# Norm squares taken from GpSimd to ScalarE and VectorE, and the beta add to accumulating DMAs, in an attention and feed-forward kernel

## The chip, the cores and the metric

The kernel runs on the 8 cores of one Trainium2 chip. Each core works on its own two sequences and never talks to another. The metric is device microseconds of the slowest core. On the engines: PE is TensorE (matmuls), DVE is VectorE, ACT is ScalarE, POOL is GpSimd, SP is SyncE, which only issues DMAs here.

## The reference

Sixteen sequences of 2048 tokens with 1024 features pass through a layer norm, 16-head causal attention with output projection, a second norm (with gamma and beta) around `x + attention`, and a gated feed-forward block behind a third norm:

```python
def _layernorm(x, axis=-1, eps=1e-5):
    ...
    return (x - m) / jnp.sqrt(v + eps)
...
        scores = jnp.where(causal, scores / jnp.sqrt(jnp.float32(E)), jnp.float32(-jnp.inf))
        attn = jax.nn.softmax(scores, axis=-1)
        out = jnp.einsum('bhst,bhte->bhse', attn, v)
        heads = out.transpose(0, 2, 1, 3).reshape(B, S, H * E)
        y = x + heads @ Wo
        ...
        y = (y - mu) * jax.lax.rsqrt(var + LN_EPS) * gamma + beta
...
        h = jax.nn.silu(gate) * up
        return jnp.einsum('bsh,dh->bsd', h, wd)
...
    x = x + _L0_attn_ref(_layernorm(x, axis=-1), ...)
    x = x + _L0_ffn_ref(_layernorm(x, axis=-1), ...)
```

(In `_L0_attn_ref` the argument `x` is the normed x.)

## The kernel before

Each core has 4096 rows of x, in 8 chunks of 512 tokens (chunks 0 to 3 are one sequence, 4 to 7 the other), each of 4 row tiles of 128. So there are 32 row tiles, t = 0 to 31.

**Attention stage.** For chunk g, PE steps through 8 head pairs and the key tiles below the diagonal (4 in chunks 0 and 4, 16 in chunks 3 and 7). It works in duos of two steps: scores of both (line 482), then a portion of the fill work, then values (L502) and sums (L515) of the duo before. ACT turns scores into probabilities `pb` (`Exp`, L882). On the last four key tiles of a pair DVE multiplies `pb` by the causal mask (L760), and PE waits for that before values. When a pair is done DVE copies it out as `an` (L745).

**Fill work** is all other matmul work: `q`, `k`, `v` projections of the next heads or the next chunk, the output projection `w`, transposes `t`, softmax broadcasts `b`, and the norm groups `nq`, `nk`. It stands in one list, `FILL`, written by hand, and `portions` spreads the list over the duos by their width. Each group fills one of two PSUM banks, `fbank[f % 2]`; group f+2 can start only when group f's bank has been read out (`emptied`). Who reads it out is in `on_act`: ACT (L842) for `q`, `k`, `v` in the prologue and chunks 0, 1, 4, 5 (and `v` in 2 and 6), DVE (L619, L621, L624) in chunks 2, 3, 6, 7. The semaphores `fea` and `fed` count this.

**Norm squares.** The kernel bounds the softmax maximum by the norms of q and k. Every `q` and `k` group, once in `qb` or `kb`, is squared by POOL into `sqb[:, i % 4, :]` (L935, 128 in all), four groups make one `nq` or `nk` matmul (L453).

**The output norm of row tile t.** The two `w` groups of t are added to x on DVE into `yb` (L644) with statistics (L577, L584). Then come `ln3_a` (L675, times gamma) and, one or two fill groups later, `ln3_x` (L683), which adds `yb` scaled to `xr[t % 3]`. `xr` must hold x + beta by then: POOL adds beta to it (L941) as soon as the second L644 of t is done, and `ln3_x` waits for it on semaphore `xb`. `ln2_s`, `ln2_z` (L700) make the input of the feed-forward block from it. ACT computes the inverse deviations in between (L813, L815), in its own order among the exps. Layer norm of later chunks of x runs on DVE too (L603).

All engines take their instructions strictly in the order written. In the code each engine has a function `after(g, kind, i)`, run when the fill group ends, so the list `FILL` sets the order on all engines at once.

**Feed-forward stage.** From 1082 us on: 8 chunks of 24 hidden tiles; PE runs gate (L545), up (L551) and down (L566) matmuls back to back, ACT the `Silu`, DVE the product. The `b` and `w` groups of chunk 7, and the output norm of tiles 28 to 31, run in its first chunk (`TAIL_DVE`). The feed-forward weights are loaded by POOL's DMA queue, with a cast from int32 to bf16, from chunk 7 on.

**POOL** issues the weight DMAs at the start, then the 128 squares and 32 beta adds, and from chunk 7 on the feed-forward weight DMAs between them.

Of the kernel before, what the change touches and what calls it, by code (L numbers as in the profile page):

```python
# [13 lines left out]
ALU = AluOpType  # L14
# [11 lines left out]
NPB = 4  # L26

# [33 lines left out]
rln r1 zd st3 r3 xb vs vx st2 r2 z2d tev gmm umm silu hm dmm oadd""".split()  # L61
# [151 lines left out]
def build_program():  # L213
# [122 lines left out]
    with ExitStack() as stack:  # L336
# [44 lines left out]

        @block.tensor
        def _(pe):
# [27 lines left out]
            def fill(g, kind, i, lo, hi):  # L411
# [38 lines left out]
                elif kind in ("nq", "nk"):  # L450
                    pe.wait_ge(S.sq, 4 * norm_no(chunk_of(g, kind, i), kind, i) + 4)
                    for j in range(4):
                        last = pe.matmul(bank[32 * j:32 * j + 32, :], heads32, sqb[:, j, :], start=True,  # L453
                                         stop=True, tile_position=(0, 32 * j), skip_group_check=True)
# [117 lines left out]
        def _(v):  # L572
# [39 lines left out]
            def evac(g, kind, i):  # L612
# [193 lines left out]
        def _(a):  # L806
# [23 lines left out]
            def evac(g, kind, i):  # L830
# [3 lines left out]
                c = chunk_of(g, kind, i)  # L834
                if kind == "q":
# [68 lines left out]
        def _(g_):  # L904
# [18 lines left out]
            def after(g, kind, i):  # L923
                if here(g, kind, i) and kind in ("q", "k"):
                    j = seq_of(chunk_of(g, kind, i), kind, i)
                    if j >= 4:
                        g_.wait_ge(S.fmm, GROUP_NO[NORMS[j // 4 - 1][1]])
                    f = GROUP_NO[g, kind, i]
                    if on_act(g, kind):
                        g_.wait_ge(S.fea, EMPTIED[f][1])  # L930
                    else:
                        g_.wait_ge(S.fed, EMPTIED[f][0])
                    c = chunk_of(g, kind, i)
                    src = qb[:, qent(c, i), :] if kind == "q" else kb[:, kent(c // 4, c % 4, i), :]
                    g_.tensor_tensor(sqb[:, i % 4, :], src, src, ALU.mult).then_inc(S.sq, 1)  # L935
                if normed(g) and kind == "w" and i % 2:
# [207 lines left out]
```

## Time and profile before

| | |
|---|---|
| median of 3 runs | 2106.58 us (2102.86 to 2150.33) |
| profiled execution, its own time | 2103.54 us |
| its span on the slowest core (core 1) | 2101.9 us |
| spans of the 8 cores | 2097.0 to 2101.9 us |
| PE busy | 1923.7 us, 92% |
| DVE busy | 828.3 us, 39% |
| ACT busy | 838.4 us, 40% |
| POOL busy | 283.4 us, 13% |
| mean granted TensorE clock | 0.983 (core 1) |

The span counts from the first to the last instruction. A share of busy time is an average over two stages: the attention stage ends at 1085 us, the feed-forward stage takes the rest.

### The profile page before, as it was taken

How to read it: one execution, taken by the hardware profiler on the slowest of the kernel's cores; microseconds unless marked ns; L12 is line 12 of the kernel's file. 1: busy time of each engine (PE TensorE's matmuls, PEld its weight loads, DVE VectorE, ACT ScalarE, POOL GpSimd, SP SyncE). 2: the span in 40 equal slices, each digit the busy share in tenths (PEclk: the TensorE clock that was granted, in tenths of full speed). 3: DMA queues.
4: the chain of work that ended last, by engine and by line, in shares of the span. 5: the costliest groups of instructions: out<-in, count | busy, mean ns of one | idle time of the engine just before them, and what ended most of it. 6: DMA issues, size and time to landing. Idle time of an engine off the chain costs nothing.

```text
span 2101.9 us, 47745 instructions; the slowest of 8 cores (2097.0 to 2101.9 us)
## 1 busy us (share of the span) xinstructions
PE 1923.7 (92%) x18592; PEld 837.3 (40%) x18592; DVE 828.3 (39%) x1393; ACT 838.4 (40%) x1177; POOL 283.4 (13%) x270
## 2 busy tenths in 40 slices
PE   4899888898887988888789999999999999999999
PEld 2444333333333433333234444444444444444444
DVE  3346647445567573643556312122121211212211
ACT  1466676786635757678763111010110101011010
POOL 5121213112122121321422000000000000000000
PEclk9999999999999999999899999999999999999999
DMA  9611202102103030152972520202002020110201
GB/s 195 116 32 48 87 22 72 62 12 69 65 22 117 27 112 12 52 120 44 165 157 73 119 70 6 95 1 68 33 27 74 6 95 1 56 45 6 85 1 51
DMA packets 61991, 132.47 MB, mean 63 GB/s; under 512 B 6864, under 2 KB 23504, under 8 KB 61776
## 3 DMA queue, kind: packets, MB, share of 16 engines
q1 hardware_dynamic: 46512, 101.80, 14.8%
q0 software_dynamic: 15264, 27.62, 8.6%
q8 instruction: 156, 2.56, 0.5%
q14 instruction: 59, 0.48, 0.1%
HBM read 115.07 MB, written 41.94 MB: 75 GB/s over the span
## 4 chain that ended last, share of the span: by engine, by line
PE 77%; issue 7%; ACT 7%; DVE 6%; DMA 2%; POOL 1%; ACTq 0%; DVEq 0%; SPq 0%; POOLq 0%
PE p L405 17%; PE s L545 16%; PE s L551 16%; PE p L566 16%; PE s L482 6%; ACT pb L882 5%; PE p L502 4%; PE p L515 2%; DVE small L577 1%; DMA wv_s<-wv 1%; DVE yb L644 1%; DVE pb L760 1%; DVE an L745 1%; DVE yb L675 1%; PE p L465 1%
## 5 line engine op out<-in xcount | busy, mean ns | idle before, releaser
L882 ACT ACTIVATE pb<-s,small 128x1024 bf16<-128x1024 f32 (+3 forms) x640 | 593.6, 985 | 208.4 <-PE s L482 206.8
L894 ACT ACTIVATE sg<-s 128x512 f32<-128x512 f32 x192 | 115.0, 599 | 832.2 <-PE s L545 832.1
L545 PE MATMUL s<-z2t,fw 128*128 128x512 bf16 x1536 | 364.5, 380 | 0.0
L551 PE MATMUL s<-z2t,fw 128*128 128x512 bf16 x1536 | 363.0, 379 | 0.0
L566 PE MATMUL p<-fw,hb 128*128 128x512 bf16 x1536 | 332.8, 379 | 0.0
L786 DVE TENSOR_TENSOR hb<-sg,s 128x512 bf16<-128x512 f32 x192 | 132.1, 688 | 495.2 <-PE s L551 475.8
L482 PE MATMUL s<-qb,kb 64*128 64x512 bf16 (+3 forms) x1280 | 199.1, 357 | 62.5 <-ACT pb L882 57.8
L545 PEld LDWEIGHTS s<-z2t,fw 128*128 128x128 bf16 x1536 | 150.0, 98 | 182.9 <-issue 4.3
L551 PEld LDWEIGHTS s<-z2t,fw 128*128 128x128 bf16 x1536 | 150.4, 98 | 181.6 <-issue 0.8
L566 PEld LDWEIGHTS p<-fw,hb 128*128 128x128 bf16 x1536 | 150.3, 98 | 181.2
L502 PE MATMUL p<-pb,vb 128*32 128x512 bf16 (+3 forms) x2560 | 180.6, 355 | 36.9 <-DVE pb L760 22.9
L800 DVE SCALAR_TENSOR_TENSOR xr<-p,xr 128x512 f32<-128x512 f32 x64 | 44.3, 692 | 271.2 <-PE p L566 271.2
L405 PE MATMUL p<-wv_s,zt 128*32 128x512 bf16 x2048 | 128.3, 384 | 19.3 <-ACT vb L842 9.3
L405 PE MATMUL p<-zt,wk_s 128*32 128x512 bf16 x2048 | 132.5, 393 | 10.8 <-DVE yb L644 3.6
L482 PEld LDWEIGHTS s<-qb,kb 64*128 64x128 bf16 x1280 | 54.8, 94 | 213.1 <-issue 209.9
L405 PE MATMUL p<-wo_s,an 128*32 128x512 bf16 x2048 | 130.2, 386 | 4.6 <-ACT qb L842 2.3
L405 PE MATMUL p<-zt,wq_s 128*32 128x512 bf16 x2048 | 132.1, 398 | 2.4 <-DVE yb L644 1.5
L515 PE MATMUL p<-pb,cb_s 128*32 128x512 bf16 (+3 forms) x1280 | 120.4, 354 | 8.1 <-ACT inv L870 8.1
L941 POOL TENSOR_TENSOR xr<-xr,bet 128x1024 f32<-128x1024 f32 x32 | 75.5, 2360 | 349.1 <-DVE yb L644 349.1
L502 PEld LDWEIGHTS p<-pb,vb 128*32 128x32 bf16 x2560 | 71.1, 97 | 114.8 <-issue 60.7
L935 POOL TENSOR_TENSOR sqb<-qb 128x512 bf16<-128x512 bf16 x64 | 81.0, 1278 | 252.7 <-ACT qb L842 131.1
L935 POOL TENSOR_TENSOR sqb<-kb 128x512 bf16<-128x512 bf16 x64 | 69.8, 1093 | 207.3 <-DVE kb L621 90.7
(64 smaller groups left out, 1224.0 us busy)
## 6 DMA issues: line engine op xcount, KB each, us to landing
xr<-x SPq DMA_DIRECT2D x67, 512.0 KB, 3.8
x<-xr SPq DMA_DIRECT2D x32, 512.0 KB, 2.8
o<-xr SPq DMA_DIRECT2D x32, 512.0 KB, 2.7
xin<-x SPq DMA_DIRECT2D x29, 512.0 KB, 3.8
z<-z2b SPq DMA_DIRECT2D x32, 256.0 KB, 2.2
zi<-z SPq DMA_DIRECT2D x128, 64.0 KB, 3.1
fw<-wg POOLq DMA_DIRECT2D x24, 256.0 KB, 13.5
fw<-wu POOLq DMA_DIRECT2D x24, 256.0 KB, 16.4
```

The source lines that it names most:

```text
L405: last = pe.matmul(bank[r, :], w_of(dc)[:, r], rhs_of(dc), start=(dc == 0), stop=(dc == 7), tile_position=(0, 32 * j), skip_group_check=True)
L482: last = pe.matmul(spair[step % 2][:, h, 0:w], kb[r, ke, c:c + 128], qb[r, qe, off:off + w], start=True, stop=True, tile_position=(64 * h, ...
L502: pe.matmul(p4[r, off:off + w], vb[:, ve, hc:hc + 32], pb[t % NPB][:, j // 2, 0:w], start=(tau == 0), stop=end, tile_position=(0, 32 * j), ...
L515: last = pe.matmul(p5[32 * j:32 * j + 32, off:off + w], onesw(pr), pb[(t + k) % NPB][:, h, 0:w], start=(pr == 0 and tau == 0), stop=(pr == ...
L545: last = pe.matmul(gbank[hc % 2], wg[hc][:, 128 * dc:128 * dc + 128], z2t[c % 2][:, dc, :], start=(dc == 0), stop=(dc == 7))
L551: last = pe.matmul(ubank[hc % 2], wu[hc][:, 128 * dc:128 * dc + 128], z2t[c % 2][:, dc, :], start=(dc == 0), stop=(dc == 7))
L566: last = pe.matmul(dbank[j % 2][:], hb[hc][:, 128 * t:128 * t + 128], wd[hc][:, 512 * half:512 * half + 512], start=(hc == 0), stop=(hc == ...
L786: v.tensor_tensor(hb[hc][:], sg[hc % 2][:], ubank[hc % 2], ALU.mult).then_inc(S.hm, 1)
L882: a.activation(pb[step % NPB][:, :, 0:w], spair[step % 2][:, :, 0:w], ACT.Exp, bias=bias[g % 2][:, pr:pr + 1], scale=0.125).then_inc(S.ex, 1)
L894: a.activation(sg[hc % 2][:], gbank[hc % 2], ACT.Silu, scale=1.0 / 127.0).then_inc(S.silu, 1)
L935: g_.tensor_tensor(sqb[:, i % 4, :], src, src, ALU.mult).then_inc(S.sq, 1)
L941: g_.tensor_tensor(xr[t % 3][:], xr[t % 3][:], bet[:], ALU.add).then_inc(S.xb, 1)
```

## The change

The squares leave POOL. Where ACT reads the bank out, it first squares it from PSUM into `sqb`, then copies it. Where DVE does, it copies first, waits for its own copy, and squares the bf16 result. `sqb` becomes a ring of five slots, for which `odd` (a small scratch tile) moves onto the bytes of `inv`. The beta add of tiles 0 to 23 becomes a DMA on POOL's queue from `bet` to `xr` that adds into its destination, issued at the same place as the add before; that of tiles 24 to 31 becomes a DVE `tensor_tensor` just ahead of `ln3_a`. POOL has only DMAs left to issue, and in the tail does not wait for the `w` groups of chunk 7 one by one.

```diff
+NBETA = 24
...
-    sqb = at("sqb", [128, 4, 512], BF16, 211968)
-
-    odd = at("odd", [128, 256], F32, 216064)
+    sqb = at("sqb", [128, 5, 512], BF16, 211968)
+
+    odd = at("odd", [128, 256], F32, 210944)
...
+        def squares_free(eng, c, kind, i):
+
+            j = seq_of(c, kind, i)
+            if j >= 5:
+                eng.wait_ge(S.fmm, GROUP_NO[NORMS[(j - 5) // 4][1]])
...
-                pe.wait_ge(S.sq, 4 * norm_no(chunk_of(g, kind, i), kind, i) + 4)
+                first = 4 * norm_no(chunk_of(g, kind, i), kind, i)
+                pe.wait_ge(S.sq, first + 4)
...
-                if kind == "q":
-                    v.tensor_copy(qb[:, qent(c, i), :], bank[:]).then_inc(S.fed, 1)
-                elif kind == "k":
-                    v.tensor_copy(kb[:, kent(c // 4, c % 4, i), :], bank[:]).then_inc(S.fed, 1)
+                if kind in ("q", "k"):
+                    dst = qb[:, qent(c, i), :] if kind == "q" else kb[:, kent(c // 4, c % 4, i), :]
+                    v.tensor_copy(dst, bank[:]).then_inc(S.fed, 1)
+                    squares_free(v, c, kind, i)
+                    v.wait_ge(S.fed, EMPTIED[f][0])
+                    v.tensor_tensor(sqb[:, seq_of(c, kind, i) % 5, :], dst, dst, ALU.mult).then_inc(S.sq, 1)
...
+                if t >= NBETA:
+                    v.tensor_tensor(xr[t % 3][:], xr[t % 3][:], bet[:], ALU.add).then_inc(S.xbv, 1)
                 v.wait_ge(S.st3, t + 1)
...
-                v.wait_ge(S.xb, t + 1)
+                if t < NBETA:
+                    v.wait_ge(S.xb, 16 * (t + 1))
+                else:
+                    v.wait_ge(S.xbv, t + 1 - NBETA)
...
+                if kind in ("q", "k"):
+                    squares_free(a, c, kind, i)
+                    a.activation(sqb[:, seq_of(c, kind, i) % 5, :], bank[:], ACT.Square).then_inc(S.sq, 1)
...
-                    g_.tensor_tensor(sqb[:, i % 4, :], src, src, ALU.mult).then_inc(S.sq, 1)
...
-                    g_.tensor_tensor(xr[t % 3][:], xr[t % 3][:], bet[:], ALU.add).then_inc(S.xb, 1)
...
+                        if normed(g) and kind == "w" and i % 2 and 4 * (g - 1) + i // 2 < NBETA:
+                            t = 4 * (g - 1) + i // 2
+                            if t == 0:
+                                g_.wait_ge(S.d_gb, 32)
+                            g_.wait_ge(S.fed, EMPTIED[GROUP_NO[g, kind, i]][0])
+                            g_.dma_start(xr[t % 3][:], bet[:], accum_op=ALU.add).then_inc(S.xb, 16)
...
-            for i in range(8):
-                after(NCH, "w", i)
```

How this stands in the engines' orders, at three places. Line numbers shift with the change: on ACT 842 becomes 860 (and the new square is 852), 813, 815 and 882 become 828, 830 and 900; on DVE 644, 675, 683, 745 and 760 become 654, 687, 698, 760 and 775.

ACT in chunk 1, around the read-out of a `k` group. Before:

```order
L882 ACTIVATE pb_61<-s,small 128x1024
L882 ACTIVATE pb_62<-s,small 128x1024
L842 ACTIVATE kb<-p 128x512
L813 ACTIVATE small<-small,cf_s 128x1
L815 ACTIVATE small<-small 128x1
L882 ACTIVATE pb_63<-s,small 128x1024
```

and with the change:

```order
L900 ACTIVATE pb_61<-s,small 128x1024
L900 ACTIVATE pb_62<-s,small 128x1024
L852 ACTIVATE sqb<-p 128x512
L860 ACTIVATE kb<-p 128x512
L828 ACTIVATE small<-small,cf_s 128x1
L830 ACTIVATE small<-small 128x1
```

A square now stands ahead of every copy of a `q` or `k` group on ACT, 72 in all, 16 in each of chunks 0, 1, 4, 5 and 8 in the prologue.

DVE in chunk 2, between the last statistics of row tile 5 and its `ln3_x`. Before:

```order
L584 BN_AGGR small<-small 128x2
L619 CAST qb<-p 128x512
L675 SCALAR_TENSOR_TENSOR yb<-yb,small,gam 128x1024
L619 CAST qb<-p 128x512
L683 SCALAR_TENSOR_TENSOR xr_57<-yb,small,xr_57 128x1024
```

and with the change:

```order
L592 BN_AGGR small<-small 128x2
L628 CAST qb<-p 128x512
L631 TENSOR_TENSOR sqb<-qb 128x512
L687 SCALAR_TENSOR_TENSOR yb<-yb,small,gam 128x1024
L628 CAST qb<-p 128x512
L631 TENSOR_TENSOR sqb<-qb 128x512
L698 SCALAR_TENSOR_TENSOR xr_57<-yb,small,xr_57 128x1024
```

DVE has 56 such squares, 16 in each of chunks 2, 3 and 6 and 8 in chunk 7.

DVE in chunk 7, row tile 24. Before:

```order
L760 TENSOR_TENSOR pb_64<-pb_64,cb_s 128x2x128
L675 SCALAR_TENSOR_TENSOR yb<-yb,small,gam 128x1024
L683 SCALAR_TENSOR_TENSOR xr_56<-yb,small,xr_56 128x1024
L745 CAST an<-p 128x512
```

and with the change:

```order
L775 TENSOR_TENSOR pb_64<-pb_64,cb_s 128x2x128
L685 TENSOR_TENSOR xr_56<-xr_56,bet 128x1024
L687 SCALAR_TENSOR_TENSOR yb<-yb,small,gam 128x1024
L698 SCALAR_TENSOR_TENSOR xr_56<-yb,small,xr_56 128x1024
L760 CAST an<-p 128x512
```

The beta add has come into DVE's line, 4 times in chunk 7 and 4 times in the first feed-forward chunk.

## Rows read from the trace of the kernel before

**Rows 1.** Windows, core 1: us, busy PE, PEld, DVE, ACT, POOL, clock, DMA; chunks 0, 1, 3, 4, feed-forward
```profile
61.10:137.10 76.00, 68.07 (x1172) 32.01 (x1176) 30.90 (x74) 41.04 (x68) 17.63 (x17) 1.00 0.37 72
137.10:250.10 113.00, 100.47 (x1604) 43.16 (x1592) 73.87 (x130) 75.49 (x113) 25.53 (x19) 0.98 0.21 67
...
393.70:570.80 177.10, 153.95 (x2212) 60.80 (x2212) 88.18 (x156) 132.56 (x159) 34.21 (x23) 0.97 0.13 43
570.80:673.00 102.20, 81.63 (x1324) 37.24 (x1328) 70.29 (x126) 41.72 (x78) 25.59 (x18) 0.95 0.23 74
...
1192.00:2101.90 909.90, 906.08 (x4199) 410.55 (x4196) 189.52 (x258) 100.63 (x168) 0.00 (x0) 1.00 0.13 43
```

**Rows 2.** Waits of PE in chunks 0 to 7: us in total, times, longest
```profile
PE s L482 <- ACT pb L882: 57.8, 126, 2.4
PE p L502 <- DVE pb L760: 22.9, 19, 4.6
PE p L502 <- DVE an L745: 13.6, 12, 3.2
...
PE p L405 <- ACT kb L842: 3.5, 5, 1.3
...
PE p L453 <- POOL sqb L935: 2.2, 2, 1.7
```

**Rows 3.** The page's costliest groups: POOL's two kinds of work
```profile
L941 POOL TENSOR_TENSOR xr<-xr,bet 128x1024 f32<-128x1024 f32 x32 | 75.5, 2360 | 349.1 <-DVE yb L644 349.1
L935 POOL TENSOR_TENSOR sqb<-qb 128x512 bf16<-128x512 bf16 x64 | 81.0, 1278 | 252.7 <-ACT qb L842 131.1
```

**Rows 4.** Single lines of DVE: count, duration in ns min/median/max, first and last start
```profile
L760 DVE TENSOR_TENSOR pb<-pb,cb_s x256: 266/285/1629, 62.8 to 1081.5; 128x256 bf16<-128x256 bf16 x128
L603 DVE TENSOR_SCALAR zb<-xin,small x29: 794/814/1989, 13.7 to 822.5; 128x1024 bf16<-128x1024 f32 x29
L675 DVE SCALAR_TENSOR_TENSOR yb<-yb,small,gam x32: 1260/1274/2382, 189.2 to 1154.1; 128x1024 f32<-128x1024 f32 x32
L700 DVE TENSOR_SCALAR z2b<-xr,small x32: 796/812/2391, 202.6 to 1170.2; 128x1024 bf16<-128x1024 f32 x32
```

**Rows 5.** Timelines of POOL, DVE and PE near 772 us: start, duration, idle before
```profile
769.62 2.36 POOL L941 TENSOR_TENSOR xr<-xr,bet 128x1024 f32<-128x1024 f32 x1 [4.84 <-DVE yb L644]
770.55 1.98 DVE L603 TENSOR_SCALAR zb<-xin,small 128x1024 bf16<-128x1024 f32 x1
772.45 0.68 DVE L745 CAST an<-p 128x512 bf16<-128x512 f32 x1
773.28 0.61 PE L502 MATMUL p<-pb,vb 128*32 128x512 bf16 x8 [1.81 <-DVE an L745]
```

**Rows 6.** Timeline of DVE: second L644 and L683 of row tiles 0 and 23
```profile
187.28 0.75 DVE L644 SCALAR_TENSOR_TENSOR yb<-xr,small,p 128x512 f32<-128x512 f32 x1
...
192.80 1.27 DVE L683 SCALAR_TENSOR_TENSOR xr<-yb,small,xr 128x1024 f32<-128x1024 f32 x1
...
906.59 0.75 DVE L644 SCALAR_TENSOR_TENSOR yb<-xr,small,p 128x512 f32<-128x512 f32 x1
...
912.44 1.28 DVE L683 SCALAR_TENSOR_TENSOR xr<-yb,small,xr 128x1024 f32<-128x1024 f32 x1
```

**Rows 7.** The page's DMA issues (median us to landing)
```profile
xr<-x SPq DMA_DIRECT2D x67, 512.0 KB, 3.8
x<-xr SPq DMA_DIRECT2D x32, 512.0 KB, 2.8
```

**Rows 8.** L949 on POOL's queue at 1152.6 us, first DMA of a burst: issue, landing
```profile
L949 POOL DMA_DIRECT2D fw<-wd x1: 573/573/573, 1152.6 to 1152.6; - x1
...
DMA to landing us min/median/max: 5.0/5.0/5.0
```

**Rows 9.** Timeline of ACT in chunk 1: read-outs and the exps behind them
```profile
149.17 0.60 ACT L842 ACTIVATE kb<-p 128x512 bf16<-128x512 f32 x1
150.02 2.12 ACT L882 ACTIVATE pb<-s,small 128x1024 bf16<-128x1024 f32 x2 [0.25 <-PE s L482]
...
160.73 0.60 ACT L842 ACTIVATE kb<-p 128x512 bf16<-128x512 f32 x1
```

**Rows 10.** Groups by line: ScalarE's table loads in the tail
```profile
L894 ACT ACT_TABLE_LOAD x6 | 7.7, 1283 | 3.2 <-PE s L545 3.2
```

**Rows 11.** Line 913 on POOL, 13.0 to 14.7 us: duration of the issue in ns
```profile
L913 POOL DMA_DIRECT2D wq_s<-wq x4: 533/536/997, 12.6 to 14.6; - x4
```

More of the change, by code:

```diff
@@ L60 @@
 d_wd0 d_wd1 d_wd2 d_xf0 d_xf1 d_xf2 d_o0 d_o1 d_o2 ex sc av mk anc sfo sln inv fmm fed fea sq bnd st1
-rln r1 zd st3 r3 xb vs vx st2 r2 z2d tev gmm umm silu hm dmm oadd""".split()
+rln r1 zd st3 r3 xb xbv vs vx st2 r2 z2d tev gmm umm silu hm dmm oadd""".split()
 Sems = namedtuple("Sems", SEMS)
@@ L450, in fill @@
                 elif kind in ("nq", "nk"):
-                    pe.wait_ge(S.sq, 4 * norm_no(chunk_of(g, kind, i), kind, i) + 4)
+                    first = 4 * norm_no(chunk_of(g, kind, i), kind, i)
+                    pe.wait_ge(S.sq, first + 4)
                     for j in range(4):
-                        last = pe.matmul(bank[32 * j:32 * j + 32, :], heads32, sqb[:, j, :], start=True,
+                        last = pe.matmul(bank[32 * j:32 * j + 32, :], heads32, sqb[:, (first + j) % 5, :], start=True,
                                          stop=True, tile_position=(0, 32 * j), skip_group_check=True)
@@ L921, in _ @@
                 g_.dma_start(wo[:, i, :], dwo[i, :, :]).then_inc(S.d_wo, 16)
[L923 to L934, printed above, removed]
-                    g_.tensor_tensor(sqb[:, i % 4, :], src, src, ALU.mult).then_inc(S.sq, 1)
-                if normed(g) and kind == "w" and i % 2:
-                    t = 4 * (g - 1) + i // 2
-                    if t == 0:
-                        g_.wait_ge(S.d_gb, 32)
-                    g_.wait_ge(S.fed, EMPTIED[GROUP_NO[g, kind, i]][0])
-                    g_.tensor_tensor(xr[t % 3][:], xr[t % 3][:], bet[:], ALU.add).then_inc(S.xb, 1)
             def ffn_weight(b):
@@ L959, in _ @@
                     for kind, i in ended(g, m):
-                        after(g, kind, i)
+                        if normed(g) and kind == "w" and i % 2 and 4 * (g - 1) + i // 2 < NBETA:
[4 more added lines that the diff above has]
+                            g_.dma_start(xr[t % 3][:], bet[:], accum_op=ALU.add).then_inc(S.xb, 16)
                         if g == 7 and (kind, i) in FREES:
```

## The prediction

> **What bounds the kernel now.** I read the windows by chunk first. In the feed-forward stage PE is busy 906.1 of 909.9 us [rows 1]: nothing there can be had or lost except in its first chunk. In the attention stage PE is busy 100.5 of 113.0 us in chunk 1, 154.0 of 177.1 in chunk 3, 81.6 of 102.2 in chunk 4 [rows 1]. What a change of this kind can move is those gaps, so the second view is PE's waits over chunks 0 to 7. They name four sources: exps on ACT (57.8 us), masks on DVE (22.9), the copy of `an` on DVE (13.6), and read-outs of the two fill banks (3.5 for `kb` on ACT and some like it). POOL itself is waited for 2.2 us only [rows 2]. So the squares and beta adds that leave POOL are hardly on the path themselves, and the price of putting them elsewhere counts in full.
>
> But POOL's work shows in a third view, the durations of single DVE lines. A mask takes 285 ns in the median and up to 1629; L603 814 and up to 1989; L675 1274 and up to 2382; L700 812 and up to 2391 [rows 4]. The timeline shows what the long ones have in common: POOL's beta add runs from 769.62 to 771.98, and an L603 begun at 770.55 ends only at 772.53, about 1.17 us beyond its median. The copy of `an` stands behind it and PE waits 1.81 us for that copy [rows 5]. POOL's own squares average 1.28 us [rows 3]. The two engines block each other. Over the kernel, what DVE instructions took beyond their line's median (28 masks, 13 L603, 7 L675, 11 L700, and 5 smaller) sums to 47 us of DVE time (the ranges are in [rows 4]).
>
> **The change part by part**, against the span of 2101.9 us.
>
> *POOL's arithmetic goes.* I followed each of PE's 46 waits on DVE behind 61 us (53 us together, of which masks and `an` are 36.5 [rows 2]) back along DVE's unbroken run of work. In 28 of them a stretched instruction stands in that run; counting for each the smaller of the wait and the stretch gives 24.5 us, the case of [rows 5] with 1.16 being a typical one. Some stretches are counted in two waits, and a part of what PE gains it will give back by coming to an exp that is not ready (that wait is there 126 times [rows 2]). I take 16 us of gain; bounds 0 and 24.5.
>
> *PE's wait for squares*, 2.2 us [rows 2]: the square on ACT is now done before the copy instead of 1.28 us after it [rows 3]. 2 us of gain; bounds 0 and 2.2.
>
> *Squares on ACT.* The nearest row is the copy of the same bank, 0.60 us [rows 9]; 72 of them. The 8 of the prologue lie in the stretch where PE waits for weights. The other 64 are 38.4 us, 16 or 9.6 us in each of chunks 0, 1, 4 and 5. In chunk 1 ACT is busy 75.5 of 113 us, in chunk 0 41 of 76 [rows 1], so the room is there, and what counts is where each stands. Behind it wait the next exp (for which PE waits) and, since the square comes first, the bank. Behind the read-out at 149.17 ACT idles 0.25 us until the next exp, so that exp comes 0.35 late; behind that at 160.73 the next work follows at once [rows 9]. In chunk 1 about 6 of the 16 have no gap behind them and 4 a gap under 0.6 us. So some 3.5 us of exps are late in each of chunks 1 and 5, of which PE, which is a portion of fill away from needing them, feels about half. In chunks 0 and 4 the next fill group but one waits for the bank instead, and 5 waits on `kb` are there already [rows 2]; I add 0.6 us at about 5 places of both. Together 1.75 + 1.75 + 3 = 6.5, rounded to 7 us of loss; bounds 0 and 38.4.
>
> *Squares on DVE*, 56 of bf16 512 wide. A mask has 256 columns at 285 ns [rows 4], a copy of 512 from PSUM 0.68 us [rows 5]; the price lies between, and nearer the mask since both work on bf16 in SBUF: 0.42 us. That is 23.5 us (16 to 38) on an engine that has just got 47 back, so DVE ends lighter. But they stand at other places than the stretches did, ahead of masks, in chunks 2, 3, 6 and 7. DVE is busy 88 of 177 us in chunk 3 [rows 1]. I take an eighth of the 23.5 as reaching PE, 3 us; bounds 0 and 10.
>
> *Beta by DMA, tiles 0 to 23.* The add on POOL took 2.36 us [rows 3]. In its place stand a POOL issue (0.57 us [rows 8]), and a 512 KB transfer that must read both tiles and write one. No row shows it. A plain 512 KB store from SBUF lands after 2.8 us, a load from HBM after 3.8 [rows 7], a casting DMA of POOL's queue, 512 KB in and 256 KB out, after 5.0 us when nothing is ahead of it [rows 8]. I take 5.4 us, near that last one, with 3.8 and 8.4 as ends (the upper is 5.0 plus 3.4, a plain store and the issue once more). The DMA is due when `ln3_x` comes up on DVE: for tile 0 that is 192.80, with the second L644 ended at 188.03, so 4.8 us; for tile 23, 912.44 against 907.34, 5.1 us [rows 6]. Of the 24 tiles 20 have 4.8 to 6.7 us, 5.8 in the mean, and the four of chunk 3 8.4 to 11.2. With 0.15 us until POOL has started, a landing after 5.4 is late in seven tiles, by 3 us together. What is late then is DVE as a whole: the masks, `an` copies and read-outs behind `ln3_x`, then ACT, which waits in its order for the statistics. I take 2 us of loss; at 3.8 us it is 0, at 8.4 us it is 55 us of DVE waiting (20 x 2.75), of which about half or 27 reaches PE.
>
> The Trainium skill speaks against this step. Row first: with an L603 running, one of POOL's DMA issues took 997 ns where the others took 533 to 536 [rows 11]. The page "SBUF — State Buffer" (Who interferes with whom, and the box on the DVE that blocks DMA) says that such a DMA's descriptors are written by GpSimd through a port that a VectorE instruction can hold for its whole length. By the row, an issue that meets an L603 or L700 lands about 0.46 us later; in tiles where that is late it costs less than 0.46 each, under 3 us in all, which lies inside the bounds.
>
> *Beta on DVE, tiles 24 to 31.* 8 times about L675's 1.27 us [rows 4]. In chunk 7, L675 was stretched by the beta add on POOL to 2.38 at worst, and is no longer: 1.27 come and up to 1.1 go. 1 us of loss in chunk 7; in the feed-forward chunk DVE has over 10 us until `ln3_x`, and it costs nothing (5 us if that cover failed).
>
> The five-slot ring, its new waits and the place of `odd` cost nothing: the norm group that `squares_free` waits for stands ahead of the group just read out on PE. If that were not so, it would cost one fill group, about 2 us.
>
> Sum: 2101.9 - 16 - 2 + 7 + 3 + 2 + 1 = 2096.9 us, 5 less. The profiled execution was 1.6 us over its span, and the median of the runs 3.0 over that execution, so 2098.5 to 2101.5; I say **2100 us**, against 2106.6.
>
> **The rivals.**
>
> *A, slower: the accumulating DMA is late.* At a landing of 8.4 us the sum is 2100 - 2 + 27 = 2125 us. For: no row shows an accumulating transfer, it has to read its destination as well, and DVE's order leaves 4.8 us in the tightest tile. Against: the bytes are few beside what the queues move. It decides from about 10 us on: then 20 tiles are late by 4.3 us, half of 87 is 43 us, over 2%.
>
> The page "Collectives: The Full Stack" (The bandwidth ceiling) says that the add of such a DMA is free, but that it needs two reads through one ring, which halves the rate of a copy. No row here shows that. On a plain store of 2.8 us it would mean at most 5.6, and with POOL's issue about 6.2 us as an estimate: 0.8 more in most of the 20 tiles, some 10 us of DVE waiting and 5 more of PE's.
>
> *B, slower: ACT becomes the bound in chunks 0, 1, 4, 5.* If two thirds of the 38.4 us reach PE through late exps and banks, it is 2100 - 7 + 25.6 = 2119 us. For: exps are already PE's largest wait. Against: ACT has 37 us free in chunk 1.
>
> *C, faster: the blocking cost more than PE's waits on DVE show.* ACT too waits for DVE's statistics ahead of exps. If all of masks and `an` (36.5 us) went, and 10 of the exps' 57.8, it would be 2106.6 - 46.5 + 7 + 3 = 2070 us.
>
> *D: ACT's `Square` needs another table than exp.* A load takes 1283 ns [rows 10]; two for each of 64 squares are 164 us, 2260 us. Against: the copies and `Ln` go between exps with no load.
>
> **How the numbers follow.** The forecast 0.60, A up to 10 us of landing 0.16, A beyond it 0.08, B 0.09, C 0.06 (a third of it beyond 2%), D 0.01. A measurement of this kernel can tell about 2%, or 42 us, from no change. Faster by more than that: 2 in 100, and 1 for C gone further. Slower: A beyond 10 us and D, 9, and 1 for A and B together. Range 2078 to 2132: the forecast's bounds (24.5 of gain and no loss on ACT give 2083), B and the milder A lie in it, the later A, D and part of C do not.
>
> **What would show each step.** Right, if L760, L603, L675, L700 have maxima within 10% of their medians, and PE's waits on masks and `an` fall from 36.5 to about 20 us; if the ACT squares take 0.6 us, and PE's waits on exps in chunks 1 and 5 grow by 2 us each; if the DVE squares take about 0.42 us; if DVE's wait ahead of `ln3_x` on the beta DMA sums to under 5 us, with a landing near 5.4. Wrong, if the landing is over 7 us, or if the stretches stay though POOL does no arithmetic, or if PE gives the gain back in its waits on exps.

## The result and the profile after

The changed kernel took 2113.35 us in the median of 8 runs (2111.27 upward), the kernel before 2106.01. The ratio is 1.0041, with a 95% interval of 1.003 to 1.0052: slower by 0.4%, clear of the noise of this comparison. Both medians take in runs far above the rest (2382.89 us here, 2150.33 and 2280.35 before), which the ratios here and below leave out; by the ratio the loss is 8.6 us, by the medians 7.3. The forecast was a gain of about 5 us.

The page of the changed kernel begins so: the span, then the busy time of each engine, its share of the span and its instructions.

```profile
span 2109.7 us, 47665 instructions; the slowest of 8 cores (2100.1 to 2109.7 us)
...
PE 1925.2 (91%) x18592; PEld 839.4 (40%) x18592; DVE 814.7 (39%) x1457; ACT 869.8 (41%) x1249; POOL 79.9 (4%) x134
```

POOL has fallen from 283.4 to 79.9 us, ACT has risen from 838.4 to 869.8. DVE has the same 39% with 56 squares and 8 adds more, since nothing stretches its instructions now. These are single DVE lines of the kernel after: count, duration in ns as min/median/max, first and last start, tile sizes. They answer to [rows 4].

```profile
L775 DVE TENSOR_TENSOR pb<-pb,cb_s x256: 266/285/296, 61.8 to 1089.9; 128x256 bf16<-128x256 bf16 x128
L611 DVE TENSOR_SCALAR zb<-xin,small x29: 793/812/839, 14.5 to 833.8; 128x1024 bf16<-128x1024 f32 x29
L687 DVE SCALAR_TENSOR_TENSOR yb<-yb,small,gam x32: 1259/1277/1285, 190.5 to 1163.0; 128x1024 f32<-128x1024 f32 x32
L715 DVE TENSOR_SCALAR z2b<-xr,small x32: 795/810/845, 204.0 to 1178.0; 128x1024 bf16<-128x1024 f32 x32
```

The masks' maximum has gone from 1629 to 296 ns, that of the long lines from about 2390 to under 1290. Summed as for the prediction, DVE's time beyond its medians was 47.5 us and is 0.1 us. The second view is PE's waits over the whole span: in total, times, longest.

```profile
PE s L490 <- ACT pb L900: 61.3, 131, 2.4
...
PE p L510 <- DVE pb L775: 18.7, 20, 2.4
...
PE p L412 <- ACT kb L860: 12.2, 17, 1.8
...
PE p L510 <- DVE an L760: 8.9, 12, 2.1
```

Against [rows 2], masks and `an` fell from 36.5 to 27.6 us only, and the wait for the bank that ACT reads out for `kb` grew from 3.8 (over the whole span) to 12.2. The same view has a wait of DVE that did not exist before:

```profile
DVE xr L698 <- DMA xr<-bet: 35.3, 12, 4.4
DVE xr L698 <- ACT small L830: 3.9, 2, 1.9
```

L698 is `ln3_x`, which waits for the DMA that adds beta. By the idle times in DVE's timeline the twelve waits of the first row are those of ten tiles of chunks 1, 4 and 5 (2.2 to 4.4 us each) and of tiles 7 and 23 (1.3 and 1.2). The other two tiles of these chunks, 1 and 17, are the second row: their DMA has landed by then, and DVE waits 1.9 us for an inverse deviation from ACT. Before the change it waited 1.5 us there:

```profile
DVE xr L683 <- ACT small L815: 2.9, 2, 1.5
```

Where the time sits is best seen by stage. The table takes for each core the time between two starts of ACT's `Ln` of 64x512 at the end of a chunk (line 866 before, 884 after), in the profiled execution, and the median over the 8 cores. The first column is everything up to the end of chunk 0, the last is what follows chunk 7; the differences between kernels are what is used. All experiments below are read in it (e6 is e6_pool_squares_no_beta). It holds one execution of each kernel. From run to run the span of a kernel's middle core varies by 1 to 4 us, in the changed kernel and in e10_split by 6, and chunk 0, which is the same code in eight of these kernels (after, e1, e3, e4, e8, e9, e10, e12), takes 137.9 to 139.8. So a difference of 2 us or less says little by itself.

```
                        0      1      2      3      4      5      6      7    rest      sum
before               137.2  113.2  143.8  177.0  102.2  113.1  140.1  155.9  1016.1  2098.5
after                138.0  117.5  140.2  173.1  109.6  116.0  138.3  157.1  1015.9  2105.6
e1_squares_only      138.4  115.3  144.1  178.3  103.6  115.7  137.9  156.1  1015.9  2105.4
e2_beta_only         138.9  113.6  141.2  169.9  105.8  113.9  137.0  158.2  1015.9  2094.5
e3_beta_none         139.0  114.2  138.3  172.8  100.7  113.6  136.7  157.0  1015.9  2088.2
e4_beta_dve          139.8  114.5  141.0  177.9  102.9  114.6  139.6  158.8  1015.9  2105.0
e5_mix               139.7  113.1  141.3  169.8  100.8  113.1  137.2  155.5  1016.8  2087.3
e6                   139.7  111.2  139.9  170.6   99.0  110.7  135.6  157.7  1015.9  2080.3
e7_copy_first        137.3  112.0  138.3  172.3   97.6  112.4  138.1  158.0  1015.9  2081.8
e8_late_x            139.1  116.5  140.8  174.9  108.4  115.8  139.7  158.6  1015.9  2109.6
e9_traffic_add       138.7  114.2  139.7  172.8  100.8  113.3  137.5  156.9  1016.0  2090.0
e12_traffic_plain    138.4  114.2  138.3  172.8  100.7  112.9  137.7  156.9  1016.0  2087.9
e10_split            137.9  115.2  140.2  173.1  106.3  115.3  138.2  157.9  1016.2  2100.3
e11_mended           135.8  113.9  139.9  172.3   99.5  113.9  138.4  154.7  1016.3  2084.9
```

After against before: chunks 2, 3 and 6 are 9.3 us shorter together, chunks 1, 4 and 5 are 14.6 longer. So the kernel lost in the chunks where ACT reads the banks out and an output norm runs as well; chunks 0 and 7 changed by about 1 us. The two windows of the kernel after that answer to chunks 1 and 4 of [rows 1] (busy PE, PEld, DVE, ACT, POOL, granted clock, DMA share, GB/s), on core 2:

```profile
136.90:255.30 118.40, 101.30 (x1604) 43.60 (x1596) 65.62 (x130) 82.14 (x128) 3.46 (x4) 0.99 0.29 82
568.60:678.40 109.80, 82.78 (x1324) 37.32 (x1328) 62.94 (x126) 48.22 (x92) 4.44 (x4) 0.95 0.32 88
```

Chunk 4 takes 7.6 us more (109.80 against 102.20) for 1.2 us more of PE work, at the same granted clock of 0.95. So this is idle time of PE, not a slower clock, and ACT, busy 48 of 110 us, is not full.

Why the DMA is waited for shows in the first tile. DVE's timeline (start, duration, idle before) from the last `yb` of tile 0 to its `ln3_x`:

```profile
188.50 0.75 DVE L654 SCALAR_TENSOR_TENSOR yb<-xr,small,p 128x512 f32<-128x512 f32 x1
189.35 0.69 DVE L585 BATCH_NORM_STATS2 small<-yb 128x6 f32<-128x512 f32 x1
190.15 0.21 DVE L592 BATCH_NORM_AGGREGATE small<-small 128x2 f32<-128x12 f32 x1
190.46 1.28 DVE L687 SCALAR_TENSOR_TENSOR yb<-yb,small,gam 128x1024 f32<-128x1024 f32 x1
191.66 0.58 DVE L775 TENSOR_TENSOR pb<-pb,cb_s 128x256 bf16<-128x256 bf16 x2
195.98 1.28 DVE L698 SCALAR_TENSOR_TENSOR xr<-yb,small,xr 128x1024 f32<-128x1024 f32 x1 [3.74 <-DMA xr<-bet]
```

And POOL's, of the same tile:

```profile
189.83 0.89 POOL L963 DMA_DIRECT2D xr<-bet  x1 [158.16 <-DVE yb L654]
```

The `yb` ends at 189.25, and DVE is ready for `ln3_x` at 192.24, 3.0 us later. The prediction had read 4.8 us off the kernel before [rows 6]. But there the same run of DVE work held these two rows, stretched by POOL's beta add itself:

```profile
189.25 2.38 DVE L675 SCALAR_TENSOR_TENSOR yb<-yb,small,gam 128x1024 f32<-128x1024 f32 x1
191.55 1.32 DVE L760 TENSOR_TENSOR pb<-pb,cb_s 128x256 bf16<-128x256 bf16 x2
```

L675 took 1.1 us more than its median and the two masks 0.74 us more than their 0.58 here: 1.8 us of the 4.8 were a stall that the change itself takes away.

The other tiles show the same. In the twelve tiles where the DMA comes late, DVE is ready for `ln3_x` 0.7 to 2.8 us sooner after `yb` than before the change, 16.2 us together; the stretches in the same runs of DVE work before were 16.5 us together.

### The profile page after: what moved, and what is told of

Its sections match the earlier page's. It is cut to its first block, busy times and chain, and to the rows that moved or that the text cites. A ratio compares the mean times of both kernels' runs of the same rounds, so it can differ in the third digit from the quotient of the medians.

```text
span 2109.7 us, 47665 instructions; the slowest of 8 cores (2100.1 to 2109.7 us)
## 1 busy us (share of the span) xinstructions
PE 1925.2 (91%) x18592; PEld 839.4 (40%) x18592; DVE 814.7 (39%) x1457; ACT 869.8 (41%) x1249; POOL 79.9 (4%) x134
## 4 chain that ended last, share of the span: by engine, by line
PE 74%; ACT 8%; issue 7%; DVE 6%; DMA 3%; POOL 0%; ACTq 0%; DVEq 0%; SPq 0%; POOLq 0%
PE p L574 16%; PE s L553 16%; PE s L559 16%; PE p L412 15%; ACT pb L900 6%; PE s L490 5%; PE p L510 4%; DMA xr<-bet 2%; DVE small L585 2%; PE p L523 2%; DMA wv_s<-wv 1%; DVE yb L654 1%; DVE an L760 1%; ACT sqb L852 1%; PE p L473 1%
## 5 line engine op out<-in xcount | busy, mean ns | idle before, releaser
L490 PE MATMUL s<-qb,kb 64*128 64x512 bf16 (+3 forms) x1280 | 197.0, 353 | 69.9 <-ACT pb L900 61.3
L510 PE MATMUL p<-pb,vb 128*32 128x512 bf16 (+3 forms) x2560 | 181.0, 355 | 29.4 <-DVE pb L775 18.7
L412 PE MATMUL p<-zt,wq_s 128*32 128x512 bf16 x2048 | 138.4, 412 | 3.2 <-DVE yb L654 2.1
L412 PEld LDWEIGHTS p<-zt,wk_s 128*32 128x32 bf16 x2048 | 50.5, 97 | 80.4 <-issue 45.2
L412 PEld LDWEIGHTS p<-zt,wq_s 128*32 128x32 bf16 x2048 | 52.6, 102 | 72.9 <-issue 38.7
L412 PEld LDWEIGHTS p<-wv_s,zt 128*32 128x32 bf16 x2048 | 50.3, 97 | 78.5 <-issue 42.6
```

What stands on the lines that cost most here:

```text
L412: last = pe.matmul(bank[r, :], w_of(dc)[:, r], rhs_of(dc), start=(dc == 0), stop=(dc == 7), tile_position=(0, 32 * j), skip_group_check=True)
L490: last = pe.matmul(spair[step % 2][:, h, 0:w], kb[r, ke, c:c + 128], qb[r, qe, off:off + w], start=True, stop=True, tile_position=(64 * h, ...
L510: pe.matmul(p4[r, off:off + w], vb[:, ve, hc:hc + 32], pb[t % NPB][:, j // 2, 0:w], start=(tau == 0), stop=end, tile_position=(0, 32 * j), ...
```

## The experiments

Each part is one kernel (in 8, two), timed against the kernel before on the same chip. "Sum" is the last column of the stage table.

**1. The squares alone leave POOL.** (e1_squares_only) The 32 beta adds stay POOL's.

```diff
-NBETA = 24
+NBETA = 32
...
-                            g_.dma_start(xr[t % 3][:], bet[:], accum_op=ALU.add).then_inc(S.xb, 16)
+                            g_.tensor_tensor(xr[t % 3][:], xr[t % 3][:], bet[:], ALU.add).then_inc(S.xb, 1)
```

> The squares are on ScalarE and VectorE as in the changed kernel, all 32 beta adds on GpSimd as before. Theory 1 (the changed kernel loses in chunks 1, 4, 5 because the accumulating DMA makes VectorE wait, 35 us in all, of which some 10 reach TensorE): 4 to 8 us under the changed kernel, so about 2098 to 2104 with ratio 0.996 to 1.000 against before; chunk 4 back near 103 us, while chunks 2 and 3 keep only half of their 4 us gains, since beta on GpSimd still stretches VectorE. Theory 2 (the loss is the square ahead of the read-out on ScalarE): no better than the changed kernel, ratio 1.003 or more, chunk 4 still near 109 us.

Measured: ratio 1.0029 (1.0015 to 1.0042), sum 2105.4, 6.9 more than before. Neither theory held whole: chunk 4 came back to 103.6 as theory 1 says, the whole did not. Most of the loss is in chunks 1 (+2.1), 4 (+1.4) and 5 (+2.6), and chunk 6 gains 2.2. DVE's time beyond its medians fell from 47.5 to 22.5 us, and masks still have a maximum of 1624 ns, now always from a beta add:

```profile
L770 DVE TENSOR_TENSOR pb<-pb,cb_s x256: 266/285/1624, 67.2 to 1089.0; 128x256 bf16<-128x256 bf16 x128
```

**2. The beta adds alone leave POOL.** (e2_beta_only) POOL squares as before; 24 beta adds by DMA, 8 by DVE.

```diff
-                if kind in ("q", "k"):
-                    squares_free(a, c, kind, i)
-                    a.activation(sqb[:, seq_of(c, kind, i) % 5, :], bank[:], ACT.Square).then_inc(S.sq, 1)
...
+                    g_.tensor_tensor(sqb[:, i % 4, :], src, src, ALU.mult).then_inc(S.sq, 1)
```

> Beta by accumulating DMA (24 tiles) and on VectorE (8 tiles), the squares on GpSimd as before. Theory 1: VectorE waits about 35 us for the DMA as in the changed kernel, and chunks 1, 4, 5 are 3 to 5 us longer each than before, ratio 1.002 to 1.005. Theory 2: those chunks are as before (113, 102, 113 us) and the whole is 2 to 8 us faster than before, ratio 0.996 to 0.999.

Measured: ratio 0.9991 (0.9981 to 1.0001), sum 2094.5. With the squares still on POOL, DVE's time beyond its medians is 17.5 us. DVE waits for the beta DMA just as in the kernel after, so it is not the squares that make the DMA late. Theory 1 had its wait, but of its chunks only chunk 4 grew by 3 us or more (105.8 against 102.2), and the whole came out as in theory 2 at its upper end:

```profile
DVE xr L689 <- DMA xr<-bet: 34.3, 14, 3.7
```

**3. No beta for tiles 0 to 23** (e3_beta_none), otherwise the kernel after.

```diff
-                            g_.dma_start(xr[t % 3][:], bet[:], accum_op=ALU.add).then_inc(S.xb, 16)
+                            pass
```

> The changed kernel with the beta add of tiles 0 to 23 left out altogether (beta is not added there; the other 8 tiles keep it), so neither DMA nor VectorE pays for it. This is the bound of what any placement of beta can give. Theory 1: chunks 1, 4 and 5 come down by 3 us each or more, the whole by 8 to 15 us, ratio 0.993 to 1.000 against before. Theory 2: they stay within 1 us of the changed kernel, and the whole within 3 us of it.

Measured: ratio 0.9945 (0.9932 to 0.9958), sum 2088.2. Against the kernel after that is 17.4 us: what 24 beta DMAs cost, 8.9 of it in chunk 4, 3.3 in chunk 1, 2.4 in chunk 5. Theory 1 held, but for chunk 5, and was exceeded in the whole.

**4. All 32 beta adds on DVE.** (e4_beta_dve)

```diff
-NBETA = 24
+NBETA = 0
```

> The changed kernel with all 32 beta adds on VectorE, 1.27 us each, and no accumulating DMA. Theory 1: 1.27 us per tile in place of up to 4 us of waiting, so chunks 1, 4, 5 gain 1 to 2 us each, and chunks 2, 3, 6, where the DMA was hidden, lose about 1 us each; the whole 0 to 4 us under the changed kernel. Theory 2: the adds are pure loss, 3 to 8 us over the changed kernel.

Measured: ratio 1.0025 (1.0014 to 1.0037), sum 2105.0. So 24 more adds of about 1.17 us, 28 us of DVE time, cost 16.8 us against the third experiment, mostly in chunk 3 (+5.1), 2 (+2.7) and 6 (+2.9). A DMA that lets DVE wait 35 us, mostly in other chunks, costs 17.4. So 0.60 of the time put on DVE reaches the end in the one case and 0.49 in the other. The whole is 0.6 us under the changed kernel, as theory 1 has it, but chunk 3 lost 4.8 us against that kernel, not 1.

**5. The squares on POOL, no beta for tiles 0 to 23** (e6): the second experiment without its DMAs.

> Squares on GpSimd as before, beta of tiles 0 to 23 left out altogether (not added there; the last 8 tiles have it from VectorE). Against the same without beta but with moved squares this prices the move of the squares alone. If moving the squares costs 2 us or more in each of chunks 0, 1, 4, 5 beyond what it saves elsewhere: 2084 to 2092 here, below the 2093.5 of that run. If GpSimd's squares still hold VectorE up as much as moving them costs: within 2 us of it. Theory 1 also expects chunk 4 at 100 to 101 us here, 5 us under the run with the DMA.

Measured: ratio 0.9906 (0.9893 to 0.9919), sum 2080.3, the first case of the expectation. This is the pivot of the study. Against before, 18.2 us are gained by taking the beta adds alone from POOL. With 128 squares still on it, DVE's time beyond its medians is 21.0 us; a mask still reaches 1129 ns:

```profile
L764 DVE TENSOR_TENSOR pb<-pb,cb_s x256: 262/284/1129, 65.9 to 1063.7; 128x256 bf16<-128x256 bf16 x128
```

PE's waits on masks and `an` have fallen from 36.5 to 23.8 us:

```profile
PE p L503 <- DVE pb L764: 15.8, 16, 3.0
...
PE p L503 <- DVE an L749: 8.0, 9, 2.1
```

Going on from here to the third kernel removes the last 21 us of stretching and yet costs 7.9 us (2088.2 - 2080.3). The same two waits are 25.0 us there, so PE does not get this second half of the stretching back:

```profile
PE p L510 <- DVE pb L773: 16.4, 18, 3.0
...
PE p L510 <- DVE an L758: 8.6, 12, 2.1
```

What the squares' move gives back by unblocking is less than it costs. And against the second experiment (2094.5) the beta DMAs cost 14.2 us on this side too.

**6. ACT copies first, then squares its copy** (e7_copy_first), on top of the third experiment. The bank is free after one pass instead of two; the square now reads SBUF.

```diff
-                    a.activation(sqb[:, seq_of(c, kind, i) % 5, :], bank[:], ACT.Square).then_inc(S.sq, 1)
...
                 a.activation(out, bank[:], ACT.Copy).then_inc(S.fea, 1)
+                if kind in ("q", "k"):
+                    squares_free(a, c, kind, i)
+                    a.wait_ge(S.fea, EMPTIED[f][1])
+                    a.activation(sqb[:, seq_of(c, kind, i) % 5, :], out, ACT.Square).then_inc(S.sq, 1)
```

> As the run without beta for tiles 0 to 23 and with moved squares, but ScalarE copies the bank first and squares the bf16 copy in SBUF after it, so the bank comes free 0.6 us earlier while ScalarE has the same work plus a wait on itself. If holding the bank is what the squares cost: 2 to 5 us faster than that run, mostly in the chunks 0, 1, 4 and 5. If ScalarE's time ahead of the exps is the cost: no difference, or slower by 16 x 0.1 to 0.2 us in each of chunks 1 and 5.

Measured: ratio 0.9922 (0.9909 to 0.9935), sum 2081.8, 6.4 us less than the third experiment: chunk 4 3.1, chunk 1 2.2, chunk 0 1.7, chunk 5 1.2 (chunk 6 is 1.4 longer). By the ratios it is 4.8 us, and their intervals just overlap; that it is the bank rests on PE's waits as well. So the first theory held. PE's waits for read-outs by ACT, without the edit (experiment 3):

```profile
PE p L412 <- ACT kb L858: 11.9, 17, 1.2
...
PE p L412 <- ACT qb L858: 6.8, 6, 1.7
```

and with it:

```profile
PE p L412 <- ACT qb L855: 5.3, 4, 1.6
PE p L412 <- ACT kb L855: 3.7, 7, 0.7
```

The bank held through the square was worth 9.7 us of PE's waiting (18.7 - 9.0) and 6.4 us of time. It is so although the square itself became slower: 597 ns from PSUM, 632 from SBUF. Against the kernel with the squares on POOL and no beta (experiment 5), 1.5 us are left (2081.8 - 2080.3), or 3.4 by the ratios, with overlapping intervals. That is the price of 72 squares on ACT and 56 on DVE less what the unblocking of DVE gives, and it is hardly told from nothing. PE's wait on exps goes from 57.7 us there to 60.4 in the third experiment and 61.3 here, so copying first does not shorten that one. In the kernel after, chunk 4's start shows what happens; ACT's timeline:

```profile
575.84 0.60 ACT L852 ACTIVATE sqb<-p 128x512 bf16<-128x512 f32 x1
576.32 0.61 ACT L860 ACTIVATE kb<-p 128x512 bf16<-128x512 f32 x1
579.14 0.60 ACT L852 ACTIVATE sqb<-p 128x512 bf16<-128x512 f32 x1 [2.22 <-PE p L412]
```

and PE's, for the same bank:

```profile
577.07 1.91 PE L412 MATMUL p<-zt,wk_s 128*32 128x512 bf16 x32 [1.82 <-ACT kb L860]
```

PE stands 1.82 us while ACT does an exp, then the square, then the copy, and ACT then idles 2.22 us for PE. The two take turns instead of overlapping.

**7. `ln3_x` later in DVE's order** (e8_late_x), on the kernel after.

```diff
-LN3_X = {("q", 1): 0, ("q", 3): 1, ("k", 1): 2, ("v", 1): 3}
+LN3_X = {("q", 1): 0, ("k", 0): 1, ("k", 2): 2, ("v", 2): 3}
```

> The changed kernel with the instruction that needs x + beta placed one fill group later for tiles 1, 2 and 3 of each chunk (k0, k2, v2 in place of q3, k1, v1); nothing else differs. Theory 1 (the DMA lands after VectorE has reached that instruction): VectorE's wait on the DMA falls from 35 us to under 20, chunk 4 gains 2 to 4 us, chunks 1 and 5 one each, the whole 3 to 7 us, ratio 0.999 to 1.002. Rival (the DMA's traffic, not its lateness, is what costs): no gain, ratio 1.003 to 1.005.

Measured: ratio 1.0049 (1.0036 to 1.0062), sum 2109.6, no gain. DVE's wait on the DMA fell only to 28.5 us, not under 20 (the fall is mostly in tiles 13 and 15), and chunks 1, 4 and 5 gained 1.0, 1.2 and 0.2 us. Chunks 3, 6 and 7 lost 1.8, 1.4 and 1.5. These are differences of the size that the same code shows from run to run, so whether a later `ln3_x` costs something there is not shown. The time is what the rival expected, but the edit took away too little of the wait to speak for it, and experiment 8 speaks against it.

**8. Only the traffic** (e9_traffic_add, e12_traffic_plain): the third experiment, and 24 DMAs of the same size at the same places, of HBM beta added into `bet`, which nobody but POOL (and DVE once, at tile 24) waits for. Then the same as plain copies.

```diff
+                            if t:
+                                g_.wait_ge(S.xb, 16 * t)
+                            g_.dma_start(bet[:], dgb[:, D:2 * D], accum_op=ALU.add).then_inc(S.xb, 16)
```

> The run without beta for tiles 0 to 23 and with moved squares, plus 24 accumulating DMAs of 512 KB at the same places on GpSimd's queue, which add beta (read from HBM) into the beta tile itself (kept out of tiles 0 to 23) and for which only GpSimd waits. Theory 1 (VectorE's wait is the cost, not the traffic or the issue): within 3 us of the run without beta, ratio 0.994 to 0.997. Rival (traffic and descriptor writing hold others up): 2100 or more, ratio 0.998 or more.

> As the run with idle accumulating DMAs, with plain ones in their place (beta is copied again from HBM, nothing is added). It prices the addition: if an accumulating DMA pays for reading its destination, the plain one lands 0.7 us or more sooner (4.5 to 5.0 against 5.5 to 6.5 us); if the fixed part dominates, both land within 0.3 us.

Measured: the adding DMAs give ratio 0.9963 (0.9949 to 0.9978) and sum 2090.0. That is 1.8 us over the third experiment (3.8 by the ratios, with overlapping intervals), of 17.4 that the real ones cost: issues and traffic cost little, and it is the wait that costs. These DMAs read HBM where the real ones read SBUF. The plain copies were run once, with sum 2087.9. The page's DMA rows (KB each, median us from issue to landing), adding and plain:

```profile
bet<-gb POOLq DMA_DIRECT2D x24, 512.0 KB, 6.6
```
```profile
bet<-gb POOLq DMA_DIRECT2D x24, 512.0 KB, 4.6
```

From the same source to the same place, the add costs 2.0 us of landing in these rows, more than the 0.7 us expected at least; over the 8 cores the medians are 5.8 to 7.0 us adding and 4.4 to 4.8 plain, and 0.35 us of the difference is the issue itself (0.88 against 0.53 us). The Trainium skill, page "Collectives: The Full Stack" (The bandwidth ceiling), says that the add itself is free and its second read is what costs, halving the rate; the direction agrees, but what shows here is 1.4 times the landing. A landing holds more than the transfer (in the next experiment half the bytes take two thirds of the time); how much of it the second read is, no run separates.

**9. Each beta DMA in two halves** (e10_split), the first issued after the first half of `yb`, on the kernel after.

```diff
+                            cols = slice(512 * (i % 2), 512 * (i % 2) + 512)
+                            g_.dma_start(xr[t % 3][:, cols], bet[:, cols], accum_op=ALU.add).then_inc(S.xb, 16)
```

> The changed kernel with each tile's accumulating DMA in two of 256 KB, the first issued after the first w group has been read out, some 2 to 4 us before the second. Theory 1: the second lands about 1 us sooner than the whole did, VectorE's wait falls from 35 us to 10 to 20, and the kernel gains about half of that, 5 to 12 us: ratio 0.998 to 1.002. Rival (a fixed landing time dominates, so halves land no sooner): wait and time as in the changed kernel, ratio 1.003 to 1.006.

Measured: ratio 1.0010 (0.9996 to 1.0024), sum 2100.3, 5.3 less than the kernel after: chunk 4 -3.3, chunk 1 -2.3. Landing and DVE's wait, on the page and in the waits:

```profile
xr<-bet POOLq DMA_DIRECT2D x48, 256.0 KB, 3.7
```
```profile
DVE xr L698 <- DMA xr<-bet: 22.9, 12, 3.7
```

The landing is 1.7 us shorter and DVE waits 12.4 us less, a little short of the 10 to 20 us that theory 1 gave for the wait. It is not the same in every tile: tile 13 waits 2.2 us less, tile 7 2.1 us more. The time follows at 0.43 us for each us of DVE's wait. Half the bytes still take 3.7 us to land, and the second halves, for which DVE waits, 3.9 to 4.0 in the median of each core.

**10. Beta by DMA only where there is time** (e5_mix), on the kernel before: tiles 4 to 11 and 20 to 23 (chunks 2, 3, 6); POOL adds it elsewhere and keeps the squares.

```diff
+def by_dma(t):
+    return 4 <= t < 12 or 20 <= t < 24
```

> The kernel before (squares on GpSimd) with beta by accumulating DMA only for tiles 4 to 11 and 20 to 23 (chunks 2, 3, 6), where VectorE reaches the add late enough, and by GpSimd as before for the other 20. Theory 1 (each chunk answers for itself: the DMA helps where it is due late and hurts where it is due early): chunks 2, 3, 6 as in the run with beta only (141, 170, 137 us), the others as before, so 10 to 14 us faster than before, ratio 0.993 to 0.996. Rival (a chunk's gain is given back in the next one): ratio 0.998 or more.

Measured: ratio 0.9940 (0.9924 to 0.9956), sum 2087.3. It beats both kernels, and chunks 2, 3 and 6 (141.3, 169.8, 137.2) are as theory 1 has them. The twelve DMAs keep DVE waiting 7.1 us:

```profile
DVE xr L690 <- DMA xr<-bet: 7.1, 4, 2.7
```

**11. The kernel after, mended** (e11_mended): ACT copies first, and beta by DMA in the same 12 tiles, by POOL in the other 20.

```diff
+                            if by_dma(t):
+                                g_.dma_start(xr[t % 3][:], bet[:], accum_op=ALU.add).then_inc(S.xbv, 16)
+                            else:
+                                g_.tensor_tensor(xr[t % 3][:], xr[t % 3][:], bet[:], ALU.add).then_inc(S.xb, 1)
```

> Both findings put right in the changed kernel: ScalarE copies the bank first and squares the copy; beta by accumulating DMA only for tiles 4 to 11 and 20 to 23, by GpSimd for the others. If the parts add: the copy-first run without beta (2082 us of span) plus 2 us in each of chunks 1, 4 and 5 and 1 in each of 2, 3, 6, so 2086 to 2092 of span, ratio 0.993 to 0.997, close to the mix with the squares left on GpSimd. If the squares' place matters beyond the bank: 5 us slower than that mix.

Measured: ratio 0.9944 (0.9931 to 0.9956), sum 2084.9, and the wait on the DMA is

```profile
DVE xr L700 <- DMA xr<-bet: 2.3, 2, 1.3
```

So both causes named here, undone, turn a loss into a gain of about 12 us (0.56%), as expected if the parts add. Moving the squares adds nothing measurable to that: experiment 10, which leaves them on POOL, has the same ratio.

## Why the prediction was wrong

From before to experiment 5, from there to 3 and from there to after, one part changes at a time, so the change splits into three measured steps. By the sums: -18.2 (beta off POOL, 8 of the adds on DVE: experiment 5 against before) + 7.9 (squares off POOL: 3 against 5) + 17.4 (beta by DMA: after against 3) = +7.1 us. By the ratios, which rest on 4 to 7 runs of each: -19.8 + 8.2 + 20.2 = +8.6. The prediction's terms in the same grouping were -16 + 1, then -2 + 7 + 3, then +2, together -5.

- **Beta by DMA, the step that failed.** Forecast +2 us, from "late in seven tiles, by 3 us together". Measured: late in 12 tiles, by 35.3 us of DVE time together, and 17.4 us of the end. The median of the landings was not mis-sized, as this row of the kernel after shows:

```profile
L963 POOL DMA_DIRECT2D xr<-bet x24: 845/862/1372, 189.8 to 917.7; - x24
...
DMA to landing us min/median/max: 4.5/5.4/9.0
```

  5.4 us was assumed and 5.4 is the median. The date was wrong. It was read as 4.8 to 6.7 us after `yb` from a trace in which POOL's add held DVE up; in tile 0 it is 3.0. The start was wrong too: the issue begins 0.54 to 0.68 us after `yb` ends, not 0.15. And a median was used where the tail counts: tiles 3, 15 and 19 land after 9.0, 8.0 and 8.1 us. For the twelve late tiles the prediction's figures leave 1.2 us of slack together. The waits of 35.3 us come of 16.2 us by which DVE is ready sooner, 5.4 of the later start of the issue, 13.0 of landings beyond 5.4 us (8.9 of it in tiles 3, 15 and 19), and 2.0 between landing and DVE's start. So the date is the largest part, and the landings' tail the next. In tile 3, SP's timeline has two loads around the issue at 233.50:

```profile
232.60 0.37 SPq L1006 DMA_DIRECT2D xr<-x  x1
234.94 0.33 SPq L1001 DMA_DIRECT2D xin<-x  x1
```

  and DVE pays for it:

```profile
242.64 1.28 DVE L698 SCALAR_TENSOR_TENSOR xr<-yb,small,xr 128x1024 f32<-128x1024 f32 x1 [4.39 <-DMA xr<-bet]
```

  The same two loads are issued around the beta DMAs of tiles 15 and 19 (at 655.23 and 657.36, at 775.90 and 778.30). But they also stand around that of tile 7 (at 374.64 and 377.39), which lands after 5.9 us, and tiles 0, 12 and 16 land after 5.8 to 6.2 us with no such load near. So what makes a landing long is open; no kernel without the loads was run. Rival A had this mechanism and "about half reaches PE", which held (17.4 of 35.3), but tied it to a landing of 8.4 us. With every landing at 5.4 us, some 22 of the 35.3 us would have stayed (an estimate: 35.3 - 13.0).

- **POOL's arithmetic goes, -16.** The sum was about right, -18.2 against -15 with beta on DVE, and the stretches vanished to the last 0.1 us. But the step gave the gain to squares and adds alike. The adds alone bring all 18.2, with 21.0 of the 47.5 us of stretching still there. What the squares' half of the stretching is worth was not measured apart from the price of their new places; with that it is a loss of 7.9, or of 1.5 with the bank released first. An add blocks DVE for up to 2.36 us at a time, a square for half as long; that this length decides was only argued.

- **The squares' move, net +8 forecast** (2 of gain, 7 and 3 of loss), **+7.9 measured.** The net is right, its parts are not. The exps that come late were to be the larger part and the bank the smaller (3 us). Copying first shows that the bank is 6.4 of the 7.9 (4.8 of 8.2 by the ratios). Everything else (exps that come late, DVE's squares, and the unblocking to set against them) is 1.5, or 3.4. That the net came out at +8 is luck in so far as it was added up from parts of the wrong size. The unit prices held: 597 ns and 425 ns.

```profile
L852 ACT ACTIVATE sqb<-p x72: 583/597/617, 28.4 to 769.3; 128x512 bf16<-128x512 f32 x72
```
```profile
L631 DVE TENSOR_TENSOR sqb<-qb x28: 425/425/428, 256.2 to 955.7; 128x512 bf16<-128x512 bf16 x28
```

- **POOL's issues behind DVE.** The prediction priced an issue that meets a long `tensor_scalar` at 0.46 us more, from one row. Ten of the 24 issues overlap an L611 or L715. Four of them, in which that instruction begins 0.45 to 0.47 us after the issue, took 1349 to 1372 ns and ended 0.08 us after it did; the six in which it begins 0.53 us or more after the issue took 845 to 862, like the other fourteen (at most 888). So where it happens it is 0.49 us more: right in size, and under 2 us in all. The Trainium skill, "SBUF — State Buffer" (Who interferes with whom), says that DVE's two-port modes shut GpSimd's descriptor writing out while `tensor_tensor` does not. The trace agrees with both: the four issues end just after the `tensor_scalar`, and the one issue that ran beside masks took 862 ns. Three that ran beside L687, a `scalar_tensor_tensor`, took 862 to 888.

- **Beta on DVE** took 1170 ns each (forecast 1270), and chunk 7 grew by 1.2 us against 1 forecast, with the other parts of the change in it.

- **Rivals.** B (ACT the bound, 2119 us) fell: with the bank released first, the squares' move costs 1.5 to 3.4 us in all, not 25.6. C (2070) fell: masks and `an` still keep PE 27.6 us, on a DVE that nothing blocks, and PE's wait on exps rose from 57.8 to 61.3. D fell: no table load stands at L852 or L860.

- **The signs that were named.** PE's waits on exps in chunks 1 and 5 grew from 4.0 to 4.8 us each, not by 2. Maxima near medians, squares' durations and the landing came as listed for "right". Masks and `an` (27.6, not 20) and DVE's wait on the beta DMA (35.3, not under 5) came as listed for "wrong".

## What to carry to other kernels

When work moves from an engine to a DMA, read its due date from a trace in which the stall that the move removes is taken out: what waited for the old work was partly slowed by it, and gets there earlier afterwards. Then take the latest landing, not the median; use the DMA only where the rows leave that much room. And when an engine gets a second pass over a PSUM bank for which PE waits, let the pass that frees the bank come first, even if the other then reads more slowly.

## What the runs showed of the hardware that was not expected

- An accumulating DMA of 512 KB lands 2.0 us later than a plain one from the same HBM source (6.6 against 4.6; by core 5.8 to 7.0 against 4.4 to 4.8), and from SBUF to SBUF in 4.5 to 9.0 us, 5.4 in the median. Half the bytes still take 3.7 us.
- POOL's DMA issue starts 0.54 to 0.68 us after the DVE instruction that releases it and takes 0.86 us, so at least 1.4 us are gone when the issue ends. A beta add on POOL itself starts 0.15 us after the same DVE instruction.
- With no arithmetic on POOL, 814.7 us of DVE work hold 0.1 us of stretching; both kinds of POOL work, adds and squares, caused about half of the 47.5 us each.
- In the changed kernel a `tensor_scalar` on DVE lengthened an issue on POOL where it began 0.45 to 0.47 us after it (1349 to 1372 ns), and not where it began from 0.53 us on (845 to 862).
- ACT squares 512 columns in 597 ns from PSUM in f32 and in 632 ns from SBUF in bf16.
